# Low halves of the experts' first weights: GpSimd in two operations in place of DVE in one

**Profile.** How to read it: one execution, slowest core, us unless ns; L and a number is a source line. 1 busy time by engine, 2 the same in 40 slices (tenths; PEclk the granted TensorE clock), 3 DMA queues, 4 the chain that set the end, 5 groups by cost and what they waited for, 6 DMA issues and landing times.

```text
span 67.1 us, 2158 instructions
## 1 busy us (share of the span) xinstructions
PE 61.2 (91%) x712; PEld 56.3 (84%) x712; DVE 50.5 (75%) x261; ACT 45.2 (67%) x151; POOL 13.1 (19%) x39
## 2 busy tenths in 40 slices
PE   1999999899899999999999999999999999999500
PEld 0586499799689998999989999989999899999400
DVE  4156779988987999899999989757898089637700
ACT  0264177576777988999867669896887966786000
POOL 5303330533851440133101031001030000000000
PEclk9999999999999999999999999999999999999996
DMA  0887999500000000000001000010000100000000
GB/s 0 284 329 218 388 283 305 234 15 5 0 0 0 10 5 0 0 0 0 0 10 43 1 0 10 6 33 0 0 0 0 38 15 5 0 21 27 0 16 23
DMA packets 1979, 3.90 MB, mean 58 GB/s; under 512 B 165, under 2 KB 941, under 8 KB 1968
## 3 DMA queue, kind: packets, MB, share of 16 engines
q1 hardware_dynamic: 1674, 3.43, 15.2%
q10 hardware_dynamic: 294, 0.33, 1.5%
HBM read 3.44 MB, written 0.33 MB: 56 GB/s over the span
## 4 chain that ended last, share of the span: by engine, by line
PE 80%; DVE 9%; issue 2%; POOL 1%; ACT 1%; DVEq 0%; POOLq 0%
PE y L519 23%; PE gate_ps L394 6%; PE hid L489 6%; PE hid L428 5%; PE hid L430 5%; PE hid L429 5%; PE lg_ps L363 4%; DVE res L1154 4%; PE cb_ps L466 2%; PE gate_ps L408 2%; PE cb_ps L394 2%; PE gate_ps L412 2%; PE hid L327 2%; PE turn_ps L382 1%; PE y L358 1%
## 5 line engine op out<-in xcount | busy, mean ns | idle before, releaser
L770 ACT ACTIVATE hidT<-hid,cols_sb 128x128 f32<-128x128 f32 x80 | 24.0, 363 | 4.8 <-PE hid L430 3.9
L519 PE MATMUL y<-we_sb,hidT 128*128 128x128 f32 x144 | 21.3, 281 | 0.0
L519 PEld LDWEIGHTS y<-we_sb,hidT 128*128 128x128 f32 x144 | 18.3, 192 | 0.0
L1154 DVE SCALAR_TENSOR_TENSOR res<-y,comb,res 128x128 f32<-128x128 f32 x36 | 12.5, 346 | 1.4 <-PE y L519 0.4
L428 PE MATMUL hid<-xf_hi,we_hi 128*128 128x128 f16 x64 | 12.0, 219 | 0.0
L429 PE MATMUL hid<-xf_lo,we_hi 128*128 128x128 f16 x64 | 12.0, 219 | 0.0
L430 PE MATMUL hid<-xf_hi,we_lo 128*128 128x128 f16 x64 | 12.0, 219 | 0.0
L363 PEld LDWEIGHTS lg_ps<-idle 128*128 128x128 f16 x95 | 6.6, 106 | 1.2 <-issue 1.1
L363 PE MATMUL lg_ps<-idle 128*128 128x128 f16 x95 | 7.4, 231 | 0.0
L275 POOL TENSOR_TENSOR rstd<-ve,neg_half 128x1 f32<-128x1 f32 x10 | 5.5, 553 | 9.4 <-DVE ve L957 5.4
L288 POOL TENSOR_TENSOR h_lo<-h,h_hi 128x64 f16<-128x64 f32 x10 | 3.3, 329 | 18.4 <-DVE h_hi L934 15.3
(11 more groups left out here) (147 smaller groups left out, 128.7 us busy)
## 6 DMA issues: line engine op xcount, KB each, us to landing
we_sb<-we SPq DMA_DIRECT2D x3, 512.0 KB, 7.5
we_sb<-we SPq DMA_DIRECT2D x1, 544.0 KB, 4.7
first_sb<-first SPq DMA_DIRECT2D x1, 352.0 KB, 3.3
cols_sb<-cols SPq DMA_DIRECT2D x1, 336.5 KB, 3.7
out<-res SPq DMA_DIRECT2D x5, 64.0 KB
whh_sb<-whh ACTq DMA_DIRECT2D x1, 256.0 KB, 3.1
xrest_sb<-xrest SPq DMA_DIRECT2D x1, 256.0 KB, 3.7
tokb_sb<-tokb ACTq DMA_DIRECT2D x1, 64.0 KB, 2.9
```

What stands on the lines that cost most here:

```text
L519: mm = pe.matmul(expert_out(t, e), hidT[e % 4][:, j, :], we2_sb[:, e, j, :], start=j == 0, stop=j == 1)
L770: a = nc.scalar.activation(hidT[e % 4][:, j, :], hid_ps[e % 2][:, j * P:(j + 1) * P], ACT.Gelu, bias=cols_sb[:, c:c + 1], scale=W1_BACK if ...
L1154: nc.vector.scalar_tensor_tensor(res[:, t, :], expert_out(t, e), comb[:, t % 2, e:e + 1], res[:, t, :], ALU.mult, ALU.add).then_inc(S[f"ac ...
```

**Timings so far.**

| | before |
|---|---|
| median of 3 runs | 69.35 us (69.01 to 72.17) |
| profiled execution, its own time | 69.14 us |
| its span, granted TensorE clock | 67.1 us, 0.992 |
| TensorE matmul busy | 61.2 us (91%) |
| DVE busy | 50.5 us (75%) |
| ScalarE busy | 45.2 us (67%) |
| GpSimd busy | 13.1 us (19%), 39 instructions |

**Task.**

```python
h = tokens(x)                                 # patches, projection, layer norm
h = h + lstm(layernorm(h))                    # 10 steps, batch 64, width 128
xf = layernorm(h).reshape(-1, 128)            # 640 rows: 5 tiles of 128
logits = relu(xf @ gw1 + gb1) @ gw2 + gb2     # gate over 8 experts, top 2
for e in range(8):                            # every expert is computed for every row
    y = gelu(xf @ we1[e] + be1[e]) @ we2[e] + be2[e]
    out = out + combine[:, e] * y
h = h + out
```

**Patch.** The four DVE operations that make `we1_lo = we1 * down_w1 - we1_hi` (one of 576 columns, three of 512) are taken out. GpSimd makes `w1_down = we1 * down_w1` in f32 (`w1_scaled`) and then `we1_lo = w1_down - we1_hi` (`w1_low`), eight operations in all, set between its reciprocal roots and low halves of the state.

```diff
-    + ["sq_w1", "w1_sum", "w1_v", "w1_k", "w1_exp", "w1_scale", "w1_hi", "w1_lo"]
+    + ["sq_w1", "w1_sum", "w1_v", "w1_k", "w1_exp", "w1_scale", "w1_hi", "w1_down", "w1_lo"]
...
+        w1_down = sb("w1_down", [P, W1])
...
+            def w1_scaled(k):
+                c0, c1 = PART_ENDS[k:k + 2]
+                pool.wait_ge(F["w1_scale"], 1)
+                nc.gpsimd.tensor_scalar(w1_down[:, c0:c1], we1_sb[:, c0:c1], down_w1, None, ALU.mult
+                                        ).then_inc(F["w1_down"], 1)
+
+            def w1_low(k):
+                c0, c1 = PART_ENDS[k:k + 2]
+                pool.wait_ge(F["w1_down"], k + 1)
+                pool.wait_ge(F["w1_hi"], k + 1)
+                nc.gpsimd.tensor_tensor(we1_lo[:, c0:c1], w1_down[:, c0:c1], we1_hi[:, c0:c1], ALU.subtract
+                                        ).then_inc(F["w1_lo"], 1)
+
...
             rstd_of(4, "a")
             hidden_low(1, 1)
+            w1_scaled(0)
             rstd_of(3, "b")
             ln_rstd(1)
+            w1_scaled(1)
             hidden_low(2, 0)
+            w1_low(0)
             hidden_low(2, 1)
+            w1_scaled(2)
             rstd_of(4, "b")
+            w1_low(1)
+            w1_scaled(3)
             ln_rstd(2)
+            w1_low(2)
             hidden_low(3, 0)
+            w1_low(3)
             hidden_low(3, 1)
             ln_rstd(3)
...
-            def w1_low(k):
-
-                c0, c1 = PART_ENDS[k:k + 2]
-                dve.wait_ge(F["w1_hi"], k + 1)
-                nc.vector.scalar_tensor_tensor(we1_lo[:, c0:c1], we1_sb[:, c0:c1], down_w1, we1_hi[:, c0:c1],
-                                               ALU.mult, ALU.subtract).then_inc(F["w1_lo"], 1)
-
...
             softmax_6(0)
             ln_out(1)
-            w1_low(0)
             combine_1(0)
...
             add_h(2)
-            w1_low(1)
             top_sort(1)
...
             front(4, 7)
-            w1_low(2)
             softmax_3(1)
...
             softmax_6(1)
-            w1_low(3)
             combine_1(1)
```

**Estimate beforehand.** TensorE, 80% of the span and nearly gapless from about 20 to 59 us, was taken to bound the kernel; 0.25 + 0.2 + 1.6 - 0.3, about 1.8 us more, gave 71.2 us, range 69.4 to 73.6.

**Effect.** New time over old: 1.068, so slower.

| | before | after |
|---|---|---|
| median of the runs | 69.53 us (69.01 to 72.17) | 75.29 us (74.21 to 78.0) |
| ratio of after to before | | 1.068 (95% interval 1.061 to 1.075) |
| profiled execution, its own time | 69.14 us | 74.23 us |
| its span | 67.1 us | 72.4 us |

The kernel is 6.8% slower; the ratio leaves out some disturbed runs that the medians hold. The busy times of the page after: GpSimd has 10.7 us more (23.8 in place of 13.1), and DVE, from which four operations were taken, is busy for longer, not shorter (51.3 us in place of 50.5).

The account below looks back on a forecast made before the run.

Parts of the forecast that it names:

- the size of the scaled copy: GpSimd's scaled copy of 512 columns, estimated from memset and subtraction times at 0.55 us.
- the relief of DVE: Four DVE operations removed, some 3 us around 24 to 35 us, off the path; worth perhaps 0.3 us.
- GpSimd's low halves of the state: Needed by TensorE every step: the one at 24.15 us moved about 0.25 us, low product at 32.37 about 1.6 late.
- TensorE would win nothing back: After the low product at 32.37 us starts about 1.6 us late, in-order TensorE has no gap to recover it.
- The size of the subtraction: GpSimd's subtraction, estimated at 1.4 us from 0.31 to 0.42 us for 64 columns.
- GpSimd's pile: Copies, roots and weight low halves ahead of the state's low half at 31.82 us, from 28.5 to near 33.6.
- late for the gate: Part 0 of the low weights, made on GpSimd, comes about 0.2 us late for the gate.
- DVE's traffic: If it slows GpSimd, subtractions take 1.8 us and the total loss becomes about 3 us.
- the strongest way to the other side: Large GpSimd operations at the memset's rate, 0.5 us each: nothing late, 69.0 us; 5% for faster by over 2%.

**Why the prediction was wrong.**

The main cause of the slowdown: the low half of the LSTM's state, which TensorE needs in every step, came late because it stood behind the new operations in GpSimd's queue. TensorE waited 4.1 us for it after the change and 0.2 us before, and ahead of both late low halves GpSimd worked without a break (22.25 to 26.55 us and 30.91 to 37.31 us). With the same eight operations put in another order on GpSimd, so that it was through with them, or nearly, when a low half could be made, the kernel took 70.48 us against 70.08 for the kernel before beside it (ratio 1.0062 in place of 1.068). The prediction had this wait; what it had wrong is the size of the scaled copy, which it put at about a third of what was measured. So it forecast 1.8 us more, and some 4.7 us came (6.8% of 69.35 us).

Point by point:

- That the relief of DVE is off the path and worth little: right. With DVE's four operations left out and nothing in their place the ratio was 0.9993 (0.9937 to 1.0049). The 0.3 us that the prediction granted for it was worked out from no row. The interval of the times is too wide to exclude it, but in the trace of that run the two low products at which the loss arose lie within 0.01 us of those before, and the end within 0.03 us.
- That the loss would arise at GpSimd's low halves of the state, at the one that GpSimd started at 24.15 us in the trace before and above all at the one at 31.82 us, and that TensorE would win nothing back: right. 1.70 us were lost by the first, 4.72 us in all by the second, and 4.72 us are still missing at the end.
- The size of the scaled copy: this step failed. The prediction took it from the memsets, 0.55 us for 512 columns. It takes 1.57 us, and 1.73 us for 576 columns, more than the two-input subtraction. Measured behind the kernel's last root, where GpSimd has nothing else to do, it was 1.56 us, while a plain copy of the same columns took 0.61 us: what was reckoned from the memsets roughly holds for the plain copy, not for the multiplication. With the four copies left out and the subtractions where they were, the ratio was 1.0114 in place of 1.068.
- The size of the subtraction: 1.4 us were estimated from the subtraction of 64 columns, 1.15 us were measured. This error was on the other side and smaller (0.25 us for each, against 1.0 us for each copy).
- What that makes of the sum: the prediction put 0.25 us at the first low half and 1.6 us at the second. Two copies of 1.73 and 1.57 us and two roots ahead of the first gave 1.70 us. Ahead of the second, GpSimd's pile of two copies, two roots and two subtractions was reckoned at 5.0 us and took 6.4 us (30.91 to 37.31 us), starting later by the first loss; put into the prediction's reckoning, these 1.4 us more turn its 1.6 us into 3.0, and 2.91 us were measured (4.72 less the 1.81 us at the low product before). So the path was right and the size of the copy alone makes up for nearly all that was missing.
- The first of the four parts of the low weights late for the gate by 0.2 us: nearly right in size; from the start of the products just ahead of that gate to the gate it took 1.17 us in place of 1.05. What the gate waited for isn't shown: this part was done at 28.09 us, the low half of the rows at 28.13, and the gate began at 28.35.
- DVE's traffic: the prediction let it slow GpSimd's subtractions to 1.8 us. It went the other way: the subtractions kept 1.15 us and DVE's operations were held up, so that DVE was busy for 51.3 us, where with the same work and GpSimd free (its four operations left out, nothing in their place) it was busy for 48.2. Ahead of the second late low half this cost nothing more: DVE's high half of the state took 0.54 us in place of about 0.22 and TensorE came to its high product later, but as GpSimd had no break up to 37.31 us, an earlier high product would only have waited longer.

What the prediction named as the strongest way to the other side, large GpSimd operations at the memset's rate (0.5 us each), is answered by the same measurement: a plain copy of 512 columns (0.61 us) comes close to that rate, neither of the two operations that were added does.

**What to carry to other kernels.**

An engine that looks idle (GpSimd was 19% busy) can still hold up the one that isn't: ask not how much work it has room for but what short operation, needed at once, would stand behind a long one in its in-order queue, and put the long ones right behind such an operation, where the next is furthest away. Take the duration of a new operation from the same kind of operation at that size, not from a memset or a copy; where the trace has none, carry the range of both through the whole sum. And moving work off an engine gains nothing where nobody waits for it: here the ratio was 0.9993.

**What the runs showed of the hardware.**

- On GpSimd a scaled copy of 512 f32 columns takes 1.56 us, a plain copy 0.61 us, and a subtraction of two inputs 1.15 us. The Trainium skill, "GPSIMD Engine Reference", section "4.1 Engine selection", says that one-input operations run there at roughly line rate; the plain copy, close to the 0.55 us reckoned from the memsets, fits that, the scaled copy doesn't, and the measurement decides. The section "3.1 Elementwise — side-by-side cycle accounting" of that page of the Trainium skill gives 4497 ns for a two-input add of 2,048 f32 columns, by which a quarter of the columns would be, as an estimate, 1.12 us; the trace agrees with 1.15 us.
- While GpSimd subtracts two inputs, a DVE operation can stand until GpSimd is done: three of them took 0.81, 1.17 and 1.14 us and ended with the subtraction, to within 0.1 us. The Trainium skill, "SBUF — State Buffer", section "Who interferes with whom", says that a DVE operation with two SBUF inputs contends with a GpSimd operation that reads SBUF, that one in a two-port mode contends with GpSimd, calls this an exclusive lock, and says for the two-port case that whoever issues first has the shared ports for the whole instruction while the other is blocked; the three operations beside the subtractions agree with such a block, though no run here shows which of the two cases each of them was. Beside a scaled copy the trace shows less, and there the measurement decides: a DVE operation of 0.22 us took 0.54 us and was done at 34.89 us, while the copy ran until 35.70 us. Why the copy held DVE for a part of its time only was not tried.
